# Leaving out the products of zeros at the start and ahead of the first average in a convolution, attention and expert block

**Profiler page.** How to read it: one execution, slowest core, us unless ns; L and a number is a source line. 1 busy time by engine, 2 the same in 40 slices (tenths; PEclk the granted TensorE clock), 3 DMA queues, 4 the chain that set the end, 5 groups by cost and what they waited for, 6 DMA issues and landing times.

```text
span 109.4 us, 2102 instructions
## 1 busy us (share of the span) xinstructions
PE 89.7 (82%) x781; PEld 47.4 (43%) x781; DVE 66.3 (61%) x189; ACT 55.6 (51%) x97; POOL 19.4 (18%) x33
## 2 busy tenths in 40 slices
PE   5973994769998899877889596598999999999920
PEld 2332983635555455436565452176333333332300
DVE  6864569779153078969719888647675090509350
ACT  4138540263755875143183964565990919191300
POOL 6900020000000000000062440000004062406330
PEclk9999589999999999999999999999999999999995
DMA  2811000039940000000000000000000000000003
GB/s 61 212 37 18 3 0 6 9 100 213 193 78 3 0 6 0 0 0 3 0 6 0 0 0 0 6 0 0 3 6 0 0 0 0 0 0 0 0 0 96
DMA packets 6457, 2.90 MB, mean 27 GB/s; under 512 B 4512, under 2 KB 6320, under 8 KB 6448
## 3 DMA queue, kind: packets, MB, share of 16 engines
q1 hardware_dynamic: 6016, 2.38, 11.4%
q10 hardware_dynamic: 432, 0.39, 1.2%
HBM read 2.51 MB, written 0.26 MB: 25 GB/s over the span
## 4 chain that ended last, share of the span: by engine, by line
PE 60%; DVE 20%; ACT 12%; issue 3%; POOL 1%; DVEq 0%; ACTq 0%
PE bank L986 13%; PE bank L949 12%; PE bank L895 5%; PE bank L830 4%; ACT pr L455 4%; PE bank L864 4%; PE bank L878 4%; PE bank L912 3%; PE bank L780 3%; DVE mx L605 3%; DVE mx L609 3%; PE bank L859 2%; PE bank L772 2%; DVE mx L608 2%; PE bank L799 2%
## 5 line engine op out<-in xcount | busy, mean ns | idle before, releaser
L499 ACT ACTIVATE hid<-bank,b1c 128x1024 f32<-128x1024 f32 x16 | 16.7, 1115 | 10.9 <-PE bank L949 9.8
L455 ACT ACTIVATE pr<-bank 128x1024 f32<-128x1024 f32 (+1 forms) x16 | 13.9, 916 | 7.4 <-PE bank L864 7.4
L986 PE MATMUL bank<-hid,w_sb 128*64 128x512 f32 x64 | 14.8, 600 | 0.0
L726 DVE SCALAR_TENSOR_TENSOR yw<-bank,b2c,wc 128x512 f32<-128x512 f32 x8 | 6.0, 751 | 12.9 <-PE bank L986 12.9
L949 PE MATMUL bank<-xn,w_sb 64*128 64x512 f32 x52 | 13.0, 617 | 0.3 <-ACT hid L499 0.3
L361 POOL TENSOR_SCALAR_AFFINE_SELECT pr<-pr 128x512 f32<-128x512 f32 x8 | 5.2, 655 | 44.5 <-ACT pr L455 44.3
L605 DVE TENSOR_REDUCE mx<-bank 128x4 f32<-128x1024 f32 x8 | 9.3, 1220 | 1.5 <-PE bank L830 1.2
L381 POOL TENSOR_TENSOR acc<-acc,yw 128x512 f32<-128x512 f32 x6 | 7.6, 1274 | 12.6 <-DVE yw L726 12.6
L864 PE MATMUL bank<-q,k 32*128 32x256 f32 (+1 forms) x128 | 7.9, 360 | 1.7 <-DVE mx L609 0.9
L830 PE MATMUL bank<-k,q 32*128 32x256 f32 (+1 forms) x128 | 8.2, 368 | 1.0 <-ACT pr L455 0.7
L986 PEld LDWEIGHTS bank<-hid,w_sb 128*64 128x64 f32 x64 | 4.1, 136 | 10.1 <-issue 7.5
(11 more groups left out here) (146 smaller groups left out, 147.4 us busy)
## 6 DMA issues: line engine op xcount, KB each, us to landing
w_sb<-in_L_ffn_W_dram SPq DMA_DIRECT2D x3, 512.0 KB, 7.1
xg<-in_x_dram SPq DMA_DIRECT2D x1, 256.0 KB, 2.9
x<-in_x_dram ACTq DMA_DIRECT2D x2, 128.0 KB, 3.7
wg<-in_L_conv_w_qkv_dram SPq DMA_DIRECT2D x2, 96.0 KB, 3.7
bqkv<-in_L_attn_b_qkv_dram SPq DMA_DIRECT2D x12, 0.1 KB, 1.5
wo1t<-in_L_attn_W_out_dram SPq DMA_DIRECT2D x8, 4.0 KB, 1.7
out_dram<-acc SPq DMA_DIRECT2D x1, 128.0 KB, 2.5
out_dram<-acc ACTq DMA_DIRECT2D x1, 128.0 KB, 2.8
```

Source lines behind the costliest of these rows:

```text
L455: nc.scalar.activation(pr[:, b, 2 * p:2 * p + 2, 0:n], two(key, 0, n), ACT.Exp, scale=SCALE[l]).then_inc(free(key), 1)
L499: nc.scalar.activation(hid[:, k % 6, :, :], two(("h", 0, k)), ACT.Gelu, bias=b1c[:, k:k + 1]).then_inc(free(("h", 0, k)), 1)
L726: nc.vector.scalar_tensor_tensor(yw[:, e % 2, :], ps(key), b2c[:, e:e + 1], wc[:, e % 2, :], ALU.add, ALU.mult).then_inc(free(key), 1)
L986: i = mm(ps(key, p0=C * s, p1=C * s + C), w2_sb[:, k, :], hid[:, k % 6, s, :], start=(j == 0), stop=(j == FT - 1))
```

**Starting point.**

| | before |
|---|---|
| median of three runs | 111.09 us |
| lowest and highest | 109.97 and 111.96 us |
| time of the profiled execution | 111.08 us |
| its span in the profile | 109.4 us |
| TensorE (PE) matmul busy | 89.7 us, 82% of the span, 781 instructions |
| VectorE (DVE) busy | 66.3 us, 61% |
| ScalarE (ACT) busy | 55.6 us, 51% |
| granted TensorE clock, mean | 0.973 |
| products of zeros (L742) | 15, busy 5.1 us |

**Computes.**

```python
x = x + conv_attention(group_norm(x, G=32))   # rms over channels, 1x1 q, k, v, 4 heads of 32, softmax over 256, 1x1 out
t = tokens(x)
t = t + attention(layer_norm(t))              # 4 heads of 16, causal softmax, out + bias
t = t + experts(layer_norm(t))                # gate: top 2 of 8; h = gelu(x @ W1[e] + b1[e]); h @ W2[e] + b2[e]
...
def _gn(v, G=32, eps=1e-05):
    g = v.reshape(B_, G, C_ // G, H_, W_)
    m = jnp.mean(g, axis=(2, 3, 4), keepdims=True)
    s = jnp.var(g, axis=(2, 3, 4), keepdims=True)
    return ((g - m) / jnp.sqrt(s + eps)).reshape(v.shape)
```

**Patch.** The thirteen products of zeros at the start are taken out, with the wait for the tile of zeros ahead of them, and the two ahead of the first average too. The tile is still written by VectorE. Everything else, the order and the banks included, is as before.

```diff
--- before.py
+++ after.py
@@ -21,7 +21,7 @@
     ("prept", 0, (8,), ((3,),), ()),
     ("prepb", 0, (16,), (), ()),
     ("square", 0, (0, 1), (), ()),
-    ("var", 0, (2, 3), ((1,), (2,)), (2, 0)),
+    ("var", 0, (2, 3), ((1,), (2,)), (0, 0)),
     ("ln", 0, (4, 9), (), ()),
     ("r", 0, (5, 12), (), ()),
     ("r2", 0, (6, 14), (), ()),
@@ -741,8 +741,6 @@
                 for _ in range(times):
                     mm(ps(key, lo), still[:, 0:P], still[:, lo:512], start=True, stop=True)
 
-            pe.wait_ge(still_set, 1)
-            idle(("prep_g", 0), 13)
             pe.wait_ge(link, 2)
             pe.wait_ge(stats, 3)
             mm(ps(("prep_g", 0), 0, 4), sel[:, :], gr[:, :, :].rearrange("p s b -> p (s b)"), start=True,
```

**After the run.** The edit cost 2.0% of the run time.

| | before | after |
|---|---|---|
| median | 111.18 us (10 runs, 109.97 to 113.28) | 112.89 us (10 runs, 112.31 to 114.28) |
| profiled execution | 111.08 us, span 109.4 us | 113.98 us, span 112.3 us |
| granted clock, mean | 0.973 | 0.963 |
| TensorE matmul busy | 89.7 us | 88.8 us |

The ratio is 1.0197, interval 1.0138 to 1.0255: slower, while the interval leaves open whether by more or less than 2%. The profiled execution of the changed kernel is one of those near 114 us.

A forecast was written before the change was run, and what follows sets the result against it. The prediction took a chain over VectorE and ScalarE to bound the kernel where the change acts. Clock losses gave +0.4 us; weighed with a 1 to 2.5 us case, +0.6 us: 111.7 us, range 110.6 to 113.0.

The forecast's parts named there:

- Nothing is gained by taking the products out: At the start and first average: removing fifteen products takes 5.1 us off TensorE time, about 0 us off the path.
- The clock is what changes: TensorE at the start: without the zeros it runs at 1.2 GHz until the projections raise it, despite a granted 1.00.
- The average and the group sum, put at +0.2 us and under +0.1 us: First stage at half clock: the 0.71 us average grows by about 0.2 us, the group sum by under 0.1.
- The clock comes back at about the same 14.7 us as before: In the projections: unbroken products raise TensorE from 1.2 GHz at about 14.7 us, as in the kernel before.
- the loss is then +0.4 us: Up to the clock's return: average, group sum and the projection's first 0.4 us (+0.2) grow, about 0.1 comes back.
- Where the kernel before keeps its clock, the loss is 1 to 2.5 us: Through the projections: a case where the old kernel has no clock fall, loss 1 to 2.5 us; weighed in for +0.6.
- The strong way to the slower side: First into second scores at half clock: 2.0 us more, then 1.4 behind the maxima, 114.5 us; slower by over 2%: 0.13.

**Why the prediction was wrong.**

The main cause of the measured 1.71 us (111.18 to 112.89 us, ratio 1.0197) is that TensorE now starts the real work at 1.2 GHz and stays there through the first average and the first projections. With only the thirteen products put back the kernel took 111.03 us, ratio 0.998 to the kernel before; with thirteen products of 8 columns in their place it took 112.86 us, ratio 1.0183. The same count of early instructions with almost no work keeps the whole loss, so it is the work and the clock that it raises. The prediction had 111.7 us, 0.6 us more than the kernel before; the measured change is nearly three times that, though 112.89 us lies inside the stated range of 110.6 to 113.0 us.

- **Nothing is gained by taking the products out.** Right. The prediction let the work at the start wait for VectorE and ScalarE and not for the zeros. VectorE started the operand of the group sum at 6.10 us, against 6.09 before. 0.9 us less busy TensorE time (5.1 us fewer zeros, and slower real work) went with a longer run.
- **The clock is what changes, though the profile's granted clock reads 1.00 at the start.** Right. Of the thirteen products of the kernel before the first last 634 ns and the later ones 379 ns under a recorded 1.00. The Trainium skill, "TensorE: Matmul & The Clock Gate", section "What's actually happening", says that "the default state is throttled, and activity releases the throttle"; the trace agrees, with an average of 1.24 us in the kernel without early work against 0.71 us with it. The same section puts the loss from this below 1% of a typical kernel's span. Here the measurement decides: the ratio is 1.0197 and the medians differ by 1.5%, in a kernel of 111 us whose slow stretch lies on the path.
- **The average and the group sum, put at +0.2 us and under +0.1 us.** This term of the sum was mis-sized. They measured +0.53 us and +0.20 us. The 0.2 us is what four projection instructions of 128 columns gain at half clock (0.22 to 0.43 us), as many columns in all as the average's two of 256. But the average's first instruction, with TensorE idle ahead of it, went from 0.48 to 0.80 us, and its second added 0.44 us in place of 0.23. A doubling of the whole piece in the chain (0.71 us) would have bounded the growth from above. So the projection starts 0.75 us late (11.64 against 10.89 us) and not 0.3.
- **The clock comes back at about the same 14.7 us as before, and the loss is then +0.4 us.** This was the step that failed. The rise is not at a fixed moment. It came at about 15.2 us in the profile of the changed kernel, at about 16.1 us in one with two products ahead of the projection, and after 17.3 us with thirteen of 8 columns. From the projection's start to VectorE's first maxima that is 5.72, 6.10 and 6.80 us, against 5.68 in the profile of the kernel before. The late rises cost up to 1.1 us on top of the 0.75. The runs of the changed kernel that carry its median were not profiled. In the profiles without a later fall 94.45 us follow the first maxima; by that, an estimate, its four runs of 112.31 to 112.65 us (recorded mean clock 0.990 to 0.991) start them 1.3 to 1.6 us later than the 16.57 us of the kernel before. That is more than the 0.75 us, as with a late rise.
- **Where the kernel before keeps its clock, the loss is 1 to 2.5 us.** Right in size, given too little weight. With seven more products of zeros, which keep the clock high from the average to the projection, the old kernel took 110.05 us, ratio 0.9917, and its projections 3.17 us in place of 4.57. The old kernel's own best runs are 109.91 to 110.15 us; the changed kernel's best of the ten is 112.31 us. Best against best (109.97 us) is 2.3 us. The sum leaned on the one profiled execution, which had the fall, as if it stood for the usual run.
- **The strong way to the slower side: the clock stays low into the second scores.** It came in another form. In the profiled execution of the changed kernel (113.98 us) the clock rose first and fell again at 22 us, after TensorE's wait for the maxima, until 28.8 us. After the first maxima this execution takes 96.62 us, where the undisturbed ones take 94.42 to 94.51: 2.1 us. With six products of zeros in that thin stretch, and a rise at about the same moment, the clock did not fall, and the execution took 112.41 us, of which 0.59 us were the zeros themselves; with four runs, that the zeros prevented the fall is not shown. So in the profiles without zeros there, and without the thirteen, an early rise was paid back later and a late one was paid at once; that this is why none of the changed kernel's ten runs came below 112.31 us is the likely reading, not shown run by run. That each run near 114 us is of this kind was seen in one profile only; their recorded mean clocks, 0.963 to 0.965, fit it, against 0.980 to 0.982 in the three of 112.86 to 113.08 us.

What decides in which execution the clock rises or falls was not settled. The two products ahead of the average are an example: put back without the thirteen, they gave 110.76 to 114.26 us, ratio 1.0078 with an interval from 0.9998 to 1.0158. They delayed the average to 8.58 us, and yet the clock rose at about 10 us in the execution that was profiled. With the thirteen in place, their absence changed nothing that could be measured.

**What to carry to other kernels.**

Work that nothing waits for can still be worth its time when it keeps TensorE at 2.4 GHz ahead of a stage that is on the path: price it from the TensorE pieces of the chain, not by its own busy time. Doubling them bounds the cost from above; here they grew by 1.5 to 1.95 times. Compare durations of the same instruction in different stretches to find the clock, because the recorded grant can read 1.00 where the products run at half speed. Where the clock's moves differ from run to run, list the cases and weigh them with the spread of the times, and don't take the one profiled execution for the usual one; and look where TensorE next sits idle, since a clock won early can be lost there.

**What the runs showed of the hardware.**

- The recorded granted clock misses the start: it reads 1.00 while the same product of zeros takes 634 and later 379 ns. An execution of 113.06 us has a recorded mean of 0.993, and one of 111.08 us has 0.973.
- A float32 average of 256 columns over 128 rows went from 0.71 to 1.24 us in the chain at half clock, and the group sum of 4 columns from 0.37 to 0.57 us: even a tiny product on the path pays. Four float32 projection instructions of 128 columns over 64 rows went from 0.22 to 0.43 us.
- Thirteen early products of 8 columns left the average at half speed (1.23 us); thirteen of 512 columns brought it to 0.71 us.
- With two products of 512 columns ahead of the average and none at the start the median was 112.3 us, against 112.89 us without them, and the single runs were spread from 110.76 to 114.26 us.
